# Changing the order of the first loads in an eight-core block of attention-like scan, gated residual and two MLPs

## The chip, the cores and the metric

The kernel runs on all 8 cores of one Trainium2 chip, the same program on each. Its time is the device time of the slowest core, in microseconds (us). Each core has five engines with queues of their own: TensorE (PE, with its weight loads PEld), VectorE (DVE), ScalarE (ACT), GpSimd (POOL) and SyncE (SP), which here issues nearly all DMAs.

## The reference

The input x is 4 sequences of 2048 rows of 256 values. Cut to what matters:

```python
xn   = layernorm(layernorm(x), n1_g, n1_b)
beta = xn @ in_proj_w.T                       # real and imaginary halves, K = 64 each
# per channel k: c[t] = sum over s <= t of (a_k * exp(i f_k))^(t-s) * beta[s]
eig  = coupling applied to c (real and imaginary halves)
x0   = layernorm(x)
x1   = x0 + sigmoid(xn @ gate_w.T + gate_b) * (eig @ out_proj_w.T)
x2   = x1 + silu(layernorm(x1, n2_g, n2_b) @ mlp_w1.T + mlp_b1) @ mlp_w2.T + mlp_b2
x    = x + layernorm(x2)
y    = layernorm(x)
z    = y + 0.5 * (silu((layernorm(y) * g + b) @ dequant(fc1) + fc1_bias) @ dequant(fc2) + fc2_bias)
out  = x + layernorm(z)
```

The sum over s is a recurrence in time, computed by the reference with FFTs over the sequence.

## The kernel before, in words

Each sequence is split in two halves of 1024 rows, so each core has 1024 rows of its own in 4 groups (g = 0 to 3) of 256 rows, two tiles of 128 each. The recurrence of a second half starts from a state that depends on the first half. Every core therefore also loads 1024 rows of "past" (the first half in reverse order, or zeros), in two transfers `past:0` and `past:1` of 512 KB, and computes the state from them: the rows' statistics, a table of powers and angles ("spiral"), the table's four chunks scaled by the rows' factors, and a product of each chunk with its rows.

Before the first row of the MLP, a core does this. VectorE makes the angles and powers, the statistics of x:0 and x:1, and the spiral, then the statistics of the past's second half (`past_stats:0`, L1171), the turned maps (`turn_by_chunk`), `past_variance`, the statistics of x:2 and x:3 and the rotation of beta, and at last `past_dots`. ScalarE makes the sines and the statistics of the past's first half (`past_sums:0`, `past_squares:0`), moves turned rows out of PSUM, scales the four chunks (`scale_spiral`), splits w1 into a high part (`high_wup`), and centres the rows of the input weight (`centre_rows`). GpSimd makes reciprocal roots (`x_factor`, `past_factor`) and, first of all, splits the gate's bias row into three bf16 rows (`split_gate_row:0`, L487 and L490). TensorE makes idle products to begin with, then `beta_bias:0` (L682, wants the input weight `win`), 18 idle products, `turn_x:0` (L601, wants the constants), `gate_product:0` (L651, wants `wgate`, and at its end the three bf16 rows), `beta:0`, `turn_spiral` 0 to 3 (L697, L699), `past_sum` 0 to 3 (L711) with `spiral_total:0` between, `couple:0` (L741, wants the coupling and the output weight), and so on to `up:0`, the first product of the MLP (L567).

The order on each engine is a list written out by hand (LOADS, TENSOR, SCALAR, VECTOR, POOL); each engine runs its list in order, and a step waits on semaphores for what it needs. LOADS is SyncE's list. Each of its steps issues one DMA (L378, L382, L386) on the same queue and waits for nothing, with one exception: `gate_rows:0` waits until GpSimd has split the gate row, then issues three small copies, which put the three bf16 rows on three partitions:

```python
def gate_rows(_):
    sp.wait_ge(gate_row_split, 4)
    for part in range(3):
        load(gate_three[part:part + 1, :], gate_parts[:, part, :], gate_three_in)
```

Sizes: cols 15.5 KB, gate_row 1 KB, win 128, const 256, each x group 256, each past half 512, wgate 256, gain_rows 128, win_rows 256, w1 1024, later_rows 256 (as written), coup 64, wout 128, w2 1024 KB. After LOADS, SyncE loads the quantised weights and scales when their buffers are free.

Of the kernel before, what the change touches and what calls it, by code (L numbers as in the profile page):

```python
# [27 lines left out]
def build(nc, D, K2, M, TOKENS):  # L28
# [41 lines left out]
    with ExitStack() as ctx:  # L70
        def sb(name, shape, dt=F32):
            return ctx.enter_context(nc.sbuf_tensor(name, shape, dt))
# [19 lines left out]
        const = sb("const_sb", [P, 4, P])  # L92
        ident, to_real, to_imag, swap = (const[:, k, :] for k in range(4))
        cols_sb = sb("cols_sb", [P, NCOL])
        gain_rows = sb("gain_rows_sb", [P, D])
        bias_sums = sb("bias_sums", [P, 2, 2])
        later_rows = sb("later_rows_sb", [P, len(LATER_ROWS), D])
        gate_row = sb("gate_row_sb", [1, D])
# [37 lines left out]
        past = sb("past", [P, PT, D])  # L136
        win_rows = sb("win_rows_sb", [P, 2, D])
# [155 lines left out]
        def in_order(text):  # L293

            return [(name, int(n)) for name, n in (step.split(":") for step in text.split())]


        LOADS = in_order("""
            cols:0 x:0 gate_row:0 win:0 const:0 past:0 x:1 wgate:0 x:2 gate_rows:0 past:1 gain_rows:0 win_rows:0
            w1:0 x:3 later_rows:0 coup:0 wout:0 w2:0""")  # L300
        TENSOR = in_order("""
            warm_in_gate:24 beta_bias:0 turn_x:0 gate_product:0 beta:0 turn_spiral:0 turn_spiral:1 turn_spiral:2
# [1249 lines left out]
```

How the kernel before makes its waits and increments, by code:

```python
        @block.sync  # L375
# [12 lines left out]
            def gate_rows(_):  # L388
                sp.wait_ge(gate_row_split, 4)
                for part in range(3):
                    load(gate_three[part:part + 1, :], gate_parts[:, part, :], gate_three_in)
# [6 lines left out]
                        win_rows=lambda _: load(win_rows[:, :, :], win_rows_d, win_rows_in),  # L398
                        gain_rows=lambda _: load(gain_rows[:, :], gain_rows_d, gain_rows_in), gate_rows=gate_rows,
                        wout=lambda _: load(wout_raw[:, :], wout_d, wout_in),
                        coup=lambda _: load(coup[:, :], coup_d, coup_in),
                        w1=lambda _: load(wup_raw, w1_d, w1_in), w2=lambda _: load(wdown_raw, w2_d, w2_in),
                        later_rows=lambda _: load(later_rows[:, :, :], later_rows_d.partition_broadcast(P),
                                                  later_rows_in))
            for name, n in LOADS:
                todo[name](n)
            sp.wait_ge(wup_lod, 4)
            sp.dma_start(fup_raw.bitcast(I32), q1_d).then_inc(q1_in, 16)
            sp.wait_ge(spiral_ps, NCH)
            sp.wait_ge(turn_made, NCH - 1)
            sp.wait_ge(spiral_made, 1)
            sp.dma_start(scales[:, :].rearrange("p (k m) -> p k m", m=M), s1_d.partition_broadcast(P)).then_inc(
                s1_in, 16)
            sp.wait_ge(wdown_lod, 4)
# [78 lines left out]
            def weight_rows(_):  # L494
                pool.wait_ge(gain_rows_in, 16)
                pool.wait_ge(win_rows_in, 16)
```

## Time and profile before

| | us |
|---|---|
| time, median of 3 runs | 149.07 (147.95 to 152.82) |
| time of the profiled execution | 149.04 |
| span of its slowest core (core 5) | 147.0 |
| spans of the 8 cores | 143.9 to 147.0 |

| engine, core 5 | busy us (share of the span) |
|---|---|
| TensorE | 133.8 (91%) |
| VectorE | 100.5 (68%) |
| ScalarE | 97.1 (66%) |
| GpSimd | 98.8 (67%) |

The span runs from the first to the last instruction of a core. Times of rows are counted from the start of that core's span. In a timeline row the columns are start us, duration us, engine, line, operation, tile written <- tiles read, partitions x elements, how many, and in brackets the idle time of the engine before it with what released it. In a row of windows the columns are the window, its length, the busy us of PE, PEld, DVE, ACT and POOL, the granted TensorE clock (1.00 is 2.4 GHz, 0.50 is 1.2 GHz), the busy share of the DMA engines and GB/s. Where a group has rows of several cores, they stand in the order in which its line names the cores. Core 5, the slowest, is the one meant where none is named.

### The profile page before, as it was taken

The numbers are of one execution on the slowest core, as the hardware profiler recorded it, in microseconds if no ns is written. First come the engines' busy times: TensorE is split into PE (matmuls) and PEld (weight loads), VectorE is DVE, ScalarE is ACT, GpSimd is POOL, SyncE is SP. The second block draws the span as 40 slices with busy tenths as digits, with TensorE's granted clock in tenths as the row PEclk, the third lists the DMA queues.
The fourth block names the chain that finished last, engine by engine and source line by source line (L and its number), as shares of the span: only waits on it lengthen the run. The fifth ranks groups of instructions, "written<-read, shape, count | busy, mean of one in ns | idle before, by whom it ended". The sixth has DMA issues, their size and how long they took to land.

```text
span 147.0 us, 2815 instructions; the slowest of 8 cores (143.9 to 147.0 us)
## 1 busy us (share of the span) xinstructions
PE 133.8 (91%) x961; PEld 122.3 (83%) x961; DVE 100.5 (68%) x349; ACT 97.1 (66%) x201; POOL 98.8 (67%) x102
## 2 busy tenths in 40 slices
PE   7977379989799999999999999999999999999950
PEld 5765268867579889999999999988989999999950
DVE  2993499699989489999564979600793508965563
ACT  4078249649569773689888777996526484967810
POOL 2455048905216997598899997999966755388071
PEclk9999978999999999999999999999999999999998
DMA  3784998000490000800600000000000000001032
GB/s 40 222 278 128 298 269 321 7 0 2 154 410 11 0 2 0 283 9 9 276 4 0 0 0 4 0 0 2 0 7 0 0 0 4 0 0 71 0 120 94
DMA packets 3855, 11.13 MB, mean 76 GB/s; under 512 B 641, under 2 KB 1410, under 8 KB 3074
## 3 DMA queue, kind: packets, MB, share of 16 engines
q1 hardware_dynamic: 3698, 10.83, 22.3%
q8 instruction: 7, 0.11, 0.3%
q10 hardware_dynamic: 144, 0.13, 0.3%
q14 instruction: 6, 0.05, 0.2%
HBM read 9.91 MB, written 1.05 MB: 75 GB/s over the span
## 4 chain that ended last, share of the span: by engine, by line
PE 76%; DMA 7%; DVE 5%; POOL 4%; ACT 3%; SPq 2%; issue 2%; DVEq 0%; ACTq 0%; POOLq 0%
PE ps_hid L567 9%; PE ps_hid L569 9%; PE ps_hid L568 9%; PE ps_acc L567 7%; PE ps_acc L568 7%; PE ps_acc L569 7%; DMA past<-x_past 4%; PE ps_gate L651 4%; PE ps_hid L711 3%; PE ps_T L601 3%; PE ps_out L670 3%; DMA gate_row_sb<-gate_row 2%; PE ps_gate L569 2%; PE ps_gate L567 2%; PE ps_gate L568 2%
## 5 line engine op out<-in xcount | busy, mean ns | idle before, releaser
L540 POOL TENSOR_TENSOR hid_lo<-past,hid_hi 128x512 fp32r<-128x512 f32 x30 | 40.6, 1358 | 18.6 <-ACT hid_hi L837 18.1
L1023 ACT ACTIVATE past<-ps_hid,cols_sb 128x256 f32<-128x256 f32 x46 | 19.2, 470 | 11.2 <-PE ps_hid L569 8.8
L837 ACT ACTIVATE hid_hi<-past 128x512 fp32r<-128x512 f32 x31 | 19.6, 632 | 1.0
L567 PE MATMUL ps_acc<-wdown_hi,hid_hi 128*128 128x256 f32 x64 | 18.5, 289 | 0.1
L567 PE MATMUL ps_hid<-x1T_hi,wup_hi 128*128 128x256 f32 x64 | 18.5, 290 | 0.0
L568 PE MATMUL ps_hid<-x1T_lo,wup_hi 128*128 128x256 f32 x64 | 18.0, 282 | 0.0
L569 PE MATMUL ps_hid<-x1T_hi,wup_lo 128*128 128x256 f32 x64 | 18.0, 282 | 0.0
L568 PE MATMUL ps_acc<-wdown_lo,hid_hi 128*128 128x256 f32 x64 | 17.9, 280 | 0.0
L569 PE MATMUL ps_acc<-wdown_hi,hid_lo 128*128 128x256 f32 x64 | 17.9, 280 | 0.0
L567 PEld LDWEIGHTS ps_acc<-wdown_hi,hid_hi 128*128 128x128 f32 x64 | 12.1, 188 | 0.3 <-POOL wdown_lo L512 0.3
L567 PEld LDWEIGHTS ps_hid<-x1T_hi,wup_hi 128*128 128x128 f32 x64 | 12.0, 188 | 0.3 <-issue 0.2
L568 PEld LDWEIGHTS ps_hid<-x1T_lo,wup_hi 128*128 128x128 f32 x64 | 12.1, 188 | 0.0
L568 PEld LDWEIGHTS ps_acc<-wdown_lo,hid_hi 128*128 128x128 f32 x64 | 12.1, 188 | 0.0
L569 PEld LDWEIGHTS ps_acc<-wdown_hi,hid_lo 128*128 128x128 f32 x64 | 12.1, 188 | 0.0
L569 PEld LDWEIGHTS ps_hid<-x1T_hi,wup_lo 128*128 128x128 f32 x64 | 12.1, 188 | 0.0
L1382 DVE SCALAR_TENSOR_TENSOR rows_g<-rows_g,sy_ratio,fc_half 128x256 f32<-128x256 f32 x8 | 5.1, 681 | 9.7 <-POOL fc_half L526 9.6
L837 ACT ACTIVATE past<-ps_T,cols_sb 128x256 f32<-128x256 f32 x16 | 8.1, 556 | 4.2 <-PE ps_T L601 3.6
L1016 ACT ACTIVATE past<-ps_hid,cols_sb 128x512 f32<-128x512 f32 x8 | 5.5, 685 | 7.3 <-PE ps_out L569 5.3
L567 PE MATMUL ps_hid<-x1T_hi,fup_hi 128*128 128x256 f32 x30 | 8.5, 285 | 0.0
L568 PE MATMUL ps_hid<-x1T_lo,fup_hi 128*128 128x256 f32 x30 | 8.5, 282 | 0.0
L569 PE MATMUL ps_hid<-x1T_hi,fup_lo 128*128 128x256 f32 x30 | 8.4, 281 | 0.0
L651 PE MATMUL ps_gate<-wgate_raw,xT 128*128 128x256 f32 x32 | 7.6, 381 | 0.8 <-ACT xT L837 0.8
(262 smaller groups left out, 426.8 us busy)
## 6 DMA issues: line engine op xcount, KB each, us to landing
scales<-s SPq DMA_DIRECT2D x2, 1024.0 KB, 6.2
x_in<-x_own SPq DMA_DIRECT2D x4, 256.0 KB, 6.7
past<-x_past SPq DMA_DIRECT2D x2, 512.0 KB, 6.3
wup_raw<-w SPq DMA_DIRECT2D x1, 1024.0 KB, 9.0
wdown_raw<-w SPq DMA_DIRECT2D x1, 1024.0 KB, 12.2
wup_raw<-q SPq DMA_DIRECT2D x1, 1024.0 KB, 6.1
wdown_raw<-q SPq DMA_DIRECT2D x1, 1024.0 KB, 6.0
out<-rows_g SPq DMA_DIRECT2D x3, 256.0 KB, 2.6
```

What stands on the lines that cost most here:

```text
L540: nc.gpsimd.tensor_tensor(low, plain, high.bitcast(F32), ALU.subtract).then_inc(low_done, 1)
L567: nc.tensor.matmul(dst, w_hi, a_hi, start=start, stop=False, **kw)
L568: nc.tensor.matmul(dst, w_hi, a_lo, start=False, stop=False, **kw)
L569: return nc.tensor.matmul(dst, w_lo, a_hi, start=False, stop=stop, **kw)
L601: last = nc.tensor.transpose(ps_T[:, k, t * P:(t + 1) * P], src[:, t, k * P:(k + 1) * P], ident)
L651: last = nc.tensor.matmul(ps_gate[:, t, :], xT[:, b, c, t * P:(t + 1) * P], wgate_raw[:, c, :], start=(c == 0 and t == 0), stop=False, ski ...
L670: last = nc.tensor.matmul(ps_out[:, t, :], back[:, b, k, t * P:(t + 1) * P], weight[:, :], start=(t == 0 and k == 0), stop=(k == len(parts ...
L711: last = nc.tensor.matmul(ps_past, spiral[c][:, t * P:(t + 1) * P], past[:, c * CT + t, :], start=(c == 0 and t == 0), stop=(c == NCH - 1 ...
L837: return nc.scalar.activation(dst, src, ACT.Identity, scale=scale, bias=bias)
L1016: last = nc.scalar.activation(plain.rearrange("p m n -> p (m n)"), ps_hid[:, q % 2, :, :].rearrange("p m n -> p (m n)"), ACT.Silu, bias=bi ...
L1023: last = nc.scalar.activation(plain[:, h, :], hidden(q, h), ACT.Silu, bias=bias[:, m:m + 1])
L1382: last = nc.vector.scalar_tensor_tensor(out=rows_g[:, g, t, :], in0=rows_g[:, g, t, :], scalar=st_y[g].ratio[:, t:t + 1], in1=fc2_half[:, ...
```

## The change

Only the order of SyncE's first loads is changed; the steps themselves, the waits and the lists of the other engines stay as they are.

```diff
         LOADS = in_order("""
-            cols:0 x:0 gate_row:0 win:0 const:0 past:0 x:1 wgate:0 x:2 gate_rows:0 past:1 gain_rows:0 win_rows:0
+            cols:0 gate_row:0 x:0 const:0 win:0 past:0 x:1 past:1 wgate:0 gate_rows:0 x:2 gain_rows:0 win_rows:0
             w1:0 x:3 later_rows:0 coup:0 wout:0 w2:0""")
```

## Rows read from the trace of the kernel before

**Rows 1.** the chain that ended last, core 5: start us, us, what

```profile
1.62 3.61 DMA gate_row_sb<-gate_row
...
7.89 0.49 POOL gate_parts L487
...
10.25 6.29 DMA past<-x_past
```

**Rows 2.** timeline, VectorE, first statistics of past:1, cores 4, 5, 6

```profile
13.95 0.75 DVE L1171 BATCH_NORM_STATS2 sp_raw<-past 128x6 f32<-128x256 f32 x2 [2.08 <-DMA past<-x_past]
16.56 0.75 DVE L1171 BATCH_NORM_STATS2 sp_raw<-past 128x6 f32<-128x256 f32 x2 [4.09 <-DMA past<-x_past]
14.84 0.75 DVE L1171 BATCH_NORM_STATS2 sp_raw<-past 128x6 f32<-128x256 f32 x2 [2.02 <-DMA past<-x_past]
```

**Rows 3.** timeline of VectorE, core 5, last instruction ahead of that

```profile
12.40 0.08 DVE L1150 DVE_READ_ACCUMULATOR scales<-scales,sin_t 64x1 f32 x1
```

**Rows 4.** timeline of TensorE, first product of the MLP, cores 4, 5

```profile
38.98 0.36 PE L567 MATMUL ps_hid<-x1T_hi,wup_hi 128*128 128x256 f32 x1
42.24 0.36 PE L567 MATMUL ps_hid<-x1T_hi,wup_hi 128*128 128x256 f32 x1
```

**Rows 5.** spans and mean granted clock of the cores

```profile
core 6: 145.2 us, clock 0.997
```

**Rows 6.** windows, cores 5, 4: PE, PEld, DVE, ACT, POOL, clock, DMA, GB/s

```profile
11.00:12.00 1.00, 0.50 (x5) 0.20 (x3) 0.93 (x9) 0.99 (x3) 0.22 (x1) 1.00 0.00 0
12.00:16.00 4.00, 3.56 (x16) 2.50 (x16) 0.46 (x4) 2.09 (x9) 1.92 (x3) 1.00 0.79 193
21.00:23.00 2.00, 1.67 (x4) 1.40 (x5) 1.92 (x14) 1.96 (x8) 1.78 (x2) 0.50 0.91 250
12.00:16.00 4.00, 3.36 (x16) 2.27 (x15) 1.98 (x10) 2.65 (x10) 1.31 (x2) 1.00 0.95 377
```

**Rows 7.** timeline of TensorE, core 4, turned products and past sums

```profile
16.32 0.68 PE L699 MATMUL ps_hid<-scanned,scales 128*128 128x128 f32 x4 [0.96 <-DVE scanned L1164]
...
18.72 1.13 PE L711 MATMUL ps_hid<-past,spiral_tab 128*128 128x256 f32 x4 [0.82 <-ACT spiral_tab L837]
...
20.64 2.84 PE L711 MATMUL ps_hid<-past,spiral_tab 128*128 128x256 f32 x12
```

**Rows 8.** timeline of TensorE, core 5

```profile
6.14 0.38 PE L682 MATMUL ps_acc<-cols_sb,win_raw 128*128 128x2 f32 x2
...
7.19 2.14 PE L580 MATMUL ps_T<-idle_rows 128*128 128x256 bf16 x18
...
12.27 1.97 PE L651 MATMUL ps_gate<-wgate_raw,xT 128*128 128x256 f32 x8 [0.77 <-ACT xT L837]
...
21.33 2.07 PE L711 MATMUL ps_hid<-past,spiral_tab 128*128 128x256 f32 x4 [0.38 <-ACT spiral_tab L837]
```

**Rows 9.** DMA issues, core 5: KB each, us from issue to landing

```profile
cols_sb<-cols SPq DMA_DIRECT2D x1, 15.5 KB, 2.2
const_sb<-const SPq DMA_DIRECT2D x1, 256.0 KB, 5.5
wup_raw<-w SPq DMA_DIRECT2D x1, 1024.0 KB, 9.0
wout_raw<-wout SPq DMA_DIRECT2D x1, 128.0 KB, 10.3
```

**Rows 10.** timeline of SyncE, core 5: start us, us

```profile
2.48 0.42 SPq L386 DMA_DIRECT2D const_sb<-const  x1
...
11.81 0.43 SPq L386 DMA_DIRECT2D wup_raw<-w  x1
...
14.15 0.45 SPq L386 DMA_DIRECT2D wout_raw<-wout  x1
```

**Rows 11.** timelines, core 5: ScalarE, high copy of w1; TensorE, couple

```profile
23.34 2.01 ACT L837 ACTIVATE wup_hi<-wup_raw 128x1024 fp32r<-128x1024 f32 x2
26.74 0.59 PE L741 MATMUL ps_acc<-wout_raw,coup_sb 128*128 128x256 f32 x2
```

## The prediction

> **What bounds the kernel now.** I read the chain of work that ended last first, over its first 60 us on the slowest core [rows 1]. It starts at the load of the gate row, which lands 3.61 us after its issue, goes through GpSimd's split of that row, which ends at 8.38, through SyncE, and into the load of the past's second half, issued at 10.25 and landed 6.29 later, at 16.54. SyncE's queue, not the data, made that load late: `gate_rows:0` waits for the split, and `past:1` stands behind it.
>
> The first statistics of the past's second half, core by core [rows 2], show the cost: VectorE sat idle 4.09 us on core 5, 2.08 on core 4, 2.02 on core 6. On core 5 the step ahead had ended at 12.48 [rows 3]. The wait is on the path to the end: from the start of these statistics to the first MLP product took 38.98 - 13.95 = 25.03 us on core 4 and 42.24 - 16.56 = 25.68 on core 5 [rows 2, 4], and after that product core 5 has 147.0 - 42.24 = 104.8 us left. So a core's span is this start plus 130 us; core 6 gives 145.2 - 14.84 = 130.4 [rows 2, 5]. Core 5's extra 0.65 is TensorE at the lower level, 1.2 GHz: its granted clock was 0.50 from 21 to 23 us [rows 6], and its four first products of the past's sums took 2.07 us where core 4's took 1.13 [rows 7, 8].
>
> **The change, part by part.** `gate_row:0` and `x:0` trade places, so do `const:0` and `win:0`; `past:1` goes from behind `gate_rows:0` to ahead of `wgate:0`, and `gate_rows:0` goes ahead of `x:2`. No instruction and no wait is added. Sums are made against the profiled execution, 149.04 us: 147.0 of span and 2.04 around it. The median of the three runs is 149.07, so both scales are the same.
>
> *Gate row ahead of x.* Its 3.61 us are long because 256 KB stand before it; the columns, first in the queue, took 2.2 [rows 9]. Issued at 1.17 it lands near 3.4, not 5.2. The split then ends near 6.5 and what SyncE issues behind it leaves about 1.8 earlier. x:0 pays: its issue slips by one slot, 0.45; against that, x's first factor no longer stands behind the split on GpSimd. VectorE's loss is between 0 and 0.45; I take 0.1, as the factor regains most.
>
> *The past's second half.* It is issued at about 3.9. Up to and with it 1,937 KB are queued, exactly what now ends with x:2 (512 in place of 256 + 256). On core 5 these had landed by 11.0, since the DMA share is 0.00 from 11 to 12 [rows 6]. VectorE is free at 12.5 + 0.1, so the wait of 4.09 becomes 0. The upper bound: were it to take the 9.0 us of the w1 load [rows 9], it would land at 12.9, a wait of 0.3. Behind it: the gate's weight lands near 11.8 (256 KB more), its product started at 12.27 [rows 8], cover 0.5; the three gate-row pieces near 12.5, wanted after the product, at 14.2; x:2, now behind the wait for the split, is issued 4 us later, at 8.4, lands by 14 and is wanted at 17 (VectorE has 4 us of steps before it). Cost 0; if the 0.5 is gone, TensorE is late by the difference. The Trainium skill (DMA: Bandwidth & Descriptors, Queues, rings and completion order) says that each DMA engine takes descriptors in ring order while the engines finish independently; by that rule each small load is held by the large ones ahead of it. The row agrees: 3.61 us for one KB [rows 1].
>
> *Constants ahead of the input weight.* The weight now lands where the constants did, at 2.48 + 5.5 = 8.0 [rows 9, 10], and not by 6.14. TensorE's queue is in order: bias product and 18 idle products stand before the first turn, and took from 6.14 to 9.33 [rows 8]. From 8.0 they end at 11.2, 0.9 after the turn of x:0 now starts (10.3). ScalarE's move is late by 0.6, the gate product starts at 12.75, and its 3.56 us of products [rows 6] end at 16.3. The next three groups of turned products, 0.5 each from the first of core 4 [rows 7], end at 17.8. The first past sum is wanted at 12.6 + (18.72 - 13.95) = 17.4 [rows 2, 7]. Late by 0.4; on core 4 the sums were done at 20.64 + 2.84 = 23.48, 0.33 before VectorE wanted them, so I take 0, upper bound 0.9. Nobody wants the constants before 9.4, so their own gain is 0.
>
> *Where the stall goes.* The stage moves up by 4 us, the loads behind it by less. The high copy of w1 started at 23.34 without waiting; w1 had landed at 11.81 + 9.0 = 20.8 [rows 9 to 11], and is now wanted at 19.3. The output weight landed at 14.15 + 10.3 = 24.4; `couple:0` started at 26.74 and is wanted at 22.7 [rows 9 to 11]. What brings them forward is only the closed gap of 1 to 1.5 us in the queue. Core 5 moved 193 GB/s from 12 to 16 us, core 4 377 [rows 6]: an odd core's gap was its neighbour's gain. So I give back 0.7 (both 0.5 to 1 late), between 0 and 2.5 (loads not forward at all, and 1 us more). The Trainium skill (same page, Specifications) puts a core's share of HBM at about 358 GB/s; at that rate both would be in time and the 0.7 would fall away, for 145.3. The rows' 193 and 377 average 285, and the sum goes by them.
>
> **Sum.** Core 5: 147.0 - 4.1 (wait) - 0.65 (clock) + 0.1 + 0.7 = 143.05. But the slowest core counts. Core 6 waited only 2.02: 145.2 - 2.0 + 0.1 + 0.7 = 144.0. The landing of the gate row had spread the cores; now they lie together. 144.0 + 2.04 = **146.0 us**.
>
> **Rivals.**
> *All cover holds (A).* No load is late: 145.2 for core 6, 144.5 with the first steps at their best. For it: neither w1 nor the output weight was waited for. Against: 4 us are taken from covers of 2.5 and 2.3.
> *The loads bind (B).* Two neighbouring cores share a rate, and w1, x:3 and the output weight are late by 2 to 2.5: 147.3 to 148. For it: 377 beside 193. Against: the gap is closed.
> *The past still comes late (C).* The change doesn't do what it says: past:1 at 14.5 or later leaves a wait of 2 and gives 148 or more. For it: past:1 took 6.29 even from an empty queue. Against: 1,937 KB were in by 11.0.
> *Slower: the input weight (D).* TensorE idles from 6.3 to 8.0 and may then be put at 1.2 GHz, as on core 5 after idling from 15.8 to 18.9. From 8.0 to the first past sum it has 3.2 + 0.5 + 0.5 (turn, five idle products) + 3.6 + 1.5 = 9.3 us of work; all at the lower level takes 18.6, the first past sum starts at 26.6 instead of 21.33 [rows 8], and the time is 149.04 + 5.3 = 154.3. It decides once 3.6 us of that work run at the lower level, from where it is slower than before. Against: the lower stretch on core 5 cost 0.65; one like it leaves 146.7, one that fell wholly on products 147.6.
>
> **Chances and range.** Forecast (145.2 to 147.0) 0.54; A below that 0.14; B 0.20; C 0.06; D 0.06. The range leaves out A's best end and what is above 148.6: **144.4 to 148.6**. About 2% is what a measurement of this kernel can tell from no change: 146.1 and 152.05. Faster by more: A's 0.14 and some 60% of the forecast, **0.47**; within: the rest of the forecast, B, C and a third of D, **0.49**; slower by more: two thirds of D, **0.04**.
>
> **What would show it.** Right: the first statistics of past:1 start at 11.8 to 13.0 on every core without a wait for the load; the cores' spans lie within 1.5 us; the first MLP product starts at 37.5 to 39; the split of the gate row starts near 3.5; the bias product waits for the input weight until 7 to 8. Wrong: ScalarE waiting for w1, TensorE for the output weight or VectorE for x:3 by over 1 us (B); VectorE waiting for the past (C); a granted clock of 0.50 between 8 and 17 us (D); or a remainder after the first MLP product other than 105 us.

## The result, and the profile after

The changed kernel takes 146.86 us (median of 16 runs, 145.71 to 150.12), the kernel before 149.26 (16 runs beside it, 147.80 to 152.82). The ratio is 0.9884, 95% interval 0.985 to 0.9919: a gain of 1.2%, real, and within the 2% called no change. The forecast was 146.0, range 144.4 to 148.6. Ratios, mean times and median spans leave out slow runs (one die longer than the other at a lower clock, or a time over 1.5% above the kernel's fastest), which leaves only two of six runs for `win_first` and for `past_only`, so that their ratios are weaker, and their traces (147.82 and 149.22 us) are of runs left out.

The profiled execution took 147.88 us, against 149.04. Its cores (span, mean granted clock):

```profile
core 2: 143.0 us, clock 0.987
...
core 4: 144.3 us, clock 0.976
core 5: 145.2 us, clock 0.973
core 6: 142.6 us, clock 0.976
```

All eight lie between 142.6 and 145.2. Core 5 went from 147.0 to 145.2, core 6 from 145.2 [rows 5] to 142.6, and core 4, the fastest before at 143.9, rose to 144.3.

**The aim of the change was reached.** The timeline of VectorE, first statistics of past:1 on cores 4, 5 and 6, answers to [rows 2]:

```profile
12.30 0.75 DVE L1171 BATCH_NORM_STATS2 sp_raw<-past 128x6 f32<-128x256 f32 x2
12.76 0.75 DVE L1171 BATCH_NORM_STATS2 sp_raw<-past 128x6 f32<-128x256 f32 x2
12.28 0.76 DVE L1171 BATCH_NORM_STATS2 sp_raw<-past 128x6 f32<-128x256 f32 x2
```

No row has a bracket: the waits of 2.08, 4.09 and 2.02 us are gone, and the eight cores start within 12.28 to 12.82. Core 5 starts 3.8 us sooner, yet its span is only 1.8 shorter.

**Where the other 2 us went** stands on TensorE, core 5, which answers to [rows 8] and [rows 4]:

```profile
7.64 0.50 PE L682 MATMUL ps_acc<-cols_sb,win_raw 128*128 128x2 f32 x2 [2.23 <-DMA win_raw<-win]
...
9.21 4.02 PE L580 MATMUL ps_T<-idle_rows 128*128 128x256 bf16 x18
13.03 1.06 PE L601 MATMUL ps_T<-const_sb,rows_g 128*128 128x128 f32 x4
...
15.29 1.97 PE L651 MATMUL ps_gate<-wgate_raw,xT 128*128 128x256 f32 x8 [0.38 <-ACT xT L837]
...
20.03 1.03 PE L711 MATMUL ps_hid<-past,spiral_tab 128*128 128x256 f32 x4
...
24.55 0.70 PE L741 MATMUL ps_acc<-wout_raw,coup_sb 128*128 128x256 f32 x2
...
40.10 0.36 PE L567 MATMUL ps_hid<-x1T_hi,wup_hi 128*128 128x256 f32 x1
```

TensorE waits 2.23 us for the input weight, and then its 18 idle products take 4.02 us in place of 2.14 [rows 8]. The turn of x:0 starts at 13.03, when its rows (ready at 10.4) and the constants (landed at 6.9) have long been there. Then everything on this engine up to the first sum of the past (20.03) is late. Core 2, whose weight came almost in time, shows the same steps undelayed:

```profile
6.52 0.35 PE L682 MATMUL ps_acc<-cols_sb,win_raw 128*128 128x2 f32 x2 [0.25 <-DMA win_raw<-win]
...
7.54 2.14 PE L580 MATMUL ps_T<-idle_rows 128*128 128x256 bf16 x18
...
37.65 0.35 PE L567 MATMUL ps_hid<-x1T_hi,wup_hi 128*128 128x256 f32 x1
```

The reason for 4.02 in place of 2.14 is the clock. In windows (the granted clock is the third number from the end), cores 5, 0 and 2:

```profile
8.00:11.00 3.00, 3.00 (x20) 2.45 (x21) 2.86 (x11) 2.37 (x10) 0.71 (x1) 0.50 0.94 285
11.00:15.00 4.00, 3.92 (x20) 2.83 (x18) 3.81 (x22) 1.47 (x5) 2.22 (x3) 0.56 1.03 305
...
8.00:11.00 3.00, 3.00 (x18) 2.23 (x18) 2.86 (x12) 2.81 (x12) 0.25 (x1) 0.50 1.01 311
11.00:15.00 4.00, 3.34 (x24) 2.77 (x22) 3.85 (x22) 2.91 (x10) 2.22 (x3) 1.00 1.00 322
...
8.00:11.00 3.00, 2.25 (x21) 1.85 (x19) 2.87 (x10) 2.52 (x10) 0.57 (x1) 1.00 0.99 292
```

Core 5 was granted 1.2 GHz (0.50) from 7.7 to 14.5 us, with cores 4 and 7 much the same; core 0 from 7.6 to 11.0, and cores 1, 3 and 6 for 3.4 us each, from 9.0, 9.7 and 9.6 on; core 2 not at all. So the cores fall in three classes: undelayed (span 143.0), a short fall (142.6 to 143.5), a long fall (144.3 to 145.2). The long ones set the time; a short one cost little here (core 6, 142.6, has the shortest span of all).

The chain that ended last, core 5, says it in its own way: it no longer passes the gate row and the past, as in [rows 1], but begins

```profile
2.47 5.03 DMA win_raw<-win
7.64 0.50 PE ps_acc L682 x2
8.46 0.51 PE ps_acc L682 x2
9.28 3.96 PE ps_T L580 x18
13.24 0.87 PE ps_T L601 x4
14.13 1.03 ACT xT L837 x2
```

A chain that runs through idle products is a chain through work whose results nobody needs: what binds here is their place in the queue and their speed.

### The profile page after: what moved, and what is told of

It reads as the page before. It is cut to its first block, busy times and chain, and to the rows that moved or that the text cites. A ratio compares the mean times of both kernels' runs of the same rounds, so it can differ in the third digit from the quotient of the medians.

```text
span 144.4 us, 2815 instructions; the slowest of 8 cores (142.6 to 145.2 us)
## 1 busy us (share of the span) xinstructions
PE 134.3 (93%) x961; PEld 122.7 (85%) x961; DVE 101.1 (70%) x349; ACT 96.8 (67%) x201; POOL 98.5 (68%) x102
## 4 chain that ended last, share of the span: by engine, by line
PE 84%; DMA 3%; ACT 3%; DVE 3%; POOL 2%; SPq 1%; issue 1%; DVEq 0%; ACTq 0%
PE ps_hid L567 10%; PE ps_hid L569 9%; PE ps_hid L568 9%; PE ps_acc L567 7%; PE ps_acc L568 7%; PE ps_acc L569 7%; PE ps_gate L651 5%; PE ps_T L601 4%; DMA win_raw<-win 3%; PE ps_T L580 3%; PE ps_out L670 3%; PE ps_hid L711 2%; PE ps_beta L638 2%; PE ps_gate L569 2%; PE ps_gate L568 2%; PE ps_gate L567 2%
## 5 line engine op out<-in xcount | busy, mean ns | idle before, releaser
L567 PEld LDWEIGHTS ps_hid<-x1T_hi,wup_hi 128*128 128x128 f32 x64 | 12.1, 189 | 0.3 <-issue 0.2
L567 PEld LDWEIGHTS ps_acc<-wdown_hi,hid_hi 128*128 128x128 f32 x64 | 12.1, 188 | 0.3 <-POOL wdown_lo L512 0.3
L568 PEld LDWEIGHTS ps_acc<-wdown_lo,hid_hi 128*128 128x128 f32 x64 | 12.1, 188 | 0.0
L569 PEld LDWEIGHTS ps_acc<-wdown_hi,hid_lo 128*128 128x128 f32 x64 | 12.1, 189 | 0.0
L569 PEld LDWEIGHTS ps_hid<-x1T_hi,wup_lo 128*128 128x128 f32 x64 | 12.1, 188 | 0.0
L837 ACT ACTIVATE xT<-ps_T,cols_sb 128x256 f32<-128x256 f32 x8 | 4.1, 558 | 5.8 <-PE ps_T L601 5.8
```

The lines of the kernel that those rows point to most:

```text
L567: nc.tensor.matmul(dst, w_hi, a_hi, start=start, stop=False, **kw)
L568: nc.tensor.matmul(dst, w_hi, a_lo, start=False, stop=False, **kw)
L569: return nc.tensor.matmul(dst, w_lo, a_hi, start=False, stop=stop, **kw)
L837: return nc.scalar.activation(dst, src, ACT.Identity, scale=scale, bias=bias)
```

## Experiments

The theory after the two traces: the removed wait was worth its whole price, and part of it came back because the input weight is late and the clock falls behind the wait (the first MLP product of seven cores is 0.2 to 2.5 us later than core 2's). Rivals: the lateness of the weight itself costs (not the clock); the loads behind the early past cost; or the gain was never there. The diffs are against the changed kernel ("after") where nothing else is said. Every ratio is to runs of before on the same chip; the first four kernels shared one chip, the next three a second, the last three a third.

**win_first: the input weight back ahead of the constants.**

```diff
-cols:0 gate_row:0 x:0 const:0 win:0 past:0 ...
+cols:0 gate_row:0 x:0 win:0 const:0 past:0 ...
```

> The changed kernel with the input weight back ahead of the constants, all else as changed. Theory I (in the changed kernel TensorE waits up to 2.2 us for the input weight and is then granted 1.2 GHz, which makes the first MLP product late by up to 2.5 us, 40.10 on core 5 beside 37.65 on core 2): no granted clock of 0.50 before 15 us, first turn of x:0 near 10.5, first MLP product at 37.5 to 38 on all cores, time about 144.9, ratio to before 0.971. Theory II (the loads behind the past's second half, w1 and the output weight, share bandwidth and bind): still about 146.9, ratio 0.984, with ScalarE or TensorE waiting for them.

Ratio 0.9815 (0.978 to 0.985), mean of two runs 145.6 us; the median of all cores' spans is 142.8, against 143.4 in after. The bias product starts at 5.9 to 6.6, the 18 idle products take 2.14 on seven of eight cores (3.62 on core 1, which had waited 1.34), and the first turn starts at 10.24 to 11.18. Against after's 0.9884 the constants' place costs 0.7%, about 1 us; from the two intervals that is anything from 0.2 to 1.2% (an estimate), and it rests on two runs. Over all six the median is 147.76, and in the trace the late cores are those whose clock fell, so the mean of two may flatter this order. The expected ratio was 0.971, with no fall of the clock before 15 us; neither came. A new wait shows, for the gate's weight, on TensorE of core 0:

```profile
13.37 3.25 PE L651 MATMUL ps_gate<-wgate_raw,xT 128*128 128x256 f32 x8 [1.93 <-DMA wgate_raw<-wgate]
...
39.58 0.35 PE L567 MATMUL ps_hid<-x1T_hi,wup_hi 128*128 128x256 f32 x1
```

The product takes 3.25 instead of 1.97 [rows 8]: the clock fell once more (0.79 on the mean of 12 to 20 us), behind another wait. So it did on cores 5 and 7, and the first MLP product of these three starts at 38.8 to 39.6, where 37.5 to 38 was expected. In after this wait was not seen, since TensorE came later than the weight.

**long_warm: after, with 18 more idle products ahead of the wait for the input weight.**

```diff
-            warm_in_gate:24 beta_bias:0 turn_x:0 ...
+            warm_in_gate:42 beta_bias:0 turn_x:0 ...
```

> The changed kernel with 42 in place of 24 idle products ahead of the bias product, so that TensorE is busy until the input weight has landed (about 7.5 us). The weight is as late as in the changed kernel; only the idling is gone. If the clock is what costs (Ia): no 0.50 in the records before 15 us, the 18 idle products take 2.1 us and not 3.4 to 4.0, first turn at 11.0, first MLP product at 38, time about 145.2. If the lateness of the weight alone costs (Ib): first MLP product at 39 or later on the slow cores, 146.5. Theory II: 146.9.

Ratio 0.9825 (0.976 to 0.989), median span 142.8. This separates the weight's lateness from the clock. TensorE of core 5:

```profile
8.54 0.28 PE L682 MATMUL ps_acc<-cols_sb,win_raw 128*128 128x2 f32 x2
...
9.49 2.14 PE L580 MATMUL ps_T<-idle_rows 128*128 128x256 bf16 x18
11.47 0.60 PE L601 MATMUL ps_T<-const_sb,rows_g 128*128 128x128 f32 x4
...
13.34 1.99 PE L651 MATMUL ps_gate<-wgate_raw,xT 128*128 128x256 f32 x8 [0.72 <-DMA wgate_raw<-wgate]
...
38.55 0.36 PE L567 MATMUL ps_hid<-x1T_hi,wup_hi 128*128 128x256 f32 x1
```

The bias product starts later than in after (8.54 against 7.64), with the loads in the same order, and still the first MLP product starts 1.55 us sooner. The granted clock is 1.00 from 8 to 24 us on all eight cores; core 5's window:

```profile
8.00:24.00 16.00, 14.90 (x106) 12.56 (x103) 14.88 (x80) 12.49 (x38) 9.87 (x11) 1.00 0.91 282
```

The weight's place costs through the clock; kept at 2.4 GHz the change gives what it gives in `win_first`. The traces show this; the times agree but would not show it alone, since the interval of 0.9825 overlaps that of after's 0.9884. The waits that are left are for the gate's weight (0.66 to 1.19 on seven cores) and the output weight (0.2 to 1.2 on five), core 6 the longest:

```profile
23.12 0.70 PE L741 MATMUL ps_acc<-wout_raw,coup_sb 128*128 128x256 f32 x2 [1.19 <-DMA wout_raw<-wout]
```

**past_only: of the change, only past:1 ahead of the gate's weight** (against before).

```diff
-cols:0 x:0 gate_row:0 win:0 const:0 past:0 x:1 wgate:0 x:2 gate_rows:0 past:1 ...
+cols:0 x:0 gate_row:0 win:0 const:0 past:0 x:1 past:1 wgate:0 x:2 gate_rows:0 ...
```

> The kernel before with one move alone: the past's second half ahead of the gate's weight; gate row, x:0, input weight and constants stay where they were, and x:2 stays ahead of the wait for the split. Theory I: VectorE's wait for the past is gone, no fall of the clock before 15 us, first MLP product at 37.4 to 38, time about 144.7, 0.970: the whole gain is in this move and the two others add nothing or take away. Theory II: 146.9 or more. Theory III (an early gate row is worth something by itself): 0.5 to 1 slower than the kernel with the weight first.

Ratio 0.9862 (0.9796 to 0.9929). The past is in time (its statistics start at 11.88 to 12.92, with no wait), but the gate's weight is late by 0.80 to 2.35 us on six of eight cores. Core 7, TensorE and its window:

```profile
14.00 3.78 PE L651 MATMUL ps_gate<-wgate_raw,xT 128*128 128x256 f32 x8 [2.35 <-DMA wgate_raw<-wgate]
...
41.37 0.36 PE L567 MATMUL ps_hid<-x1T_hi,wup_hi 128*128 128x256 f32 x1
```

```profile
13.00:20.00 7.00, 6.00 (x15) 4.06 (x16) 5.41 (x37) 2.11 (x8) 4.83 (x6) 0.51 1.00 313
```

Core 6 waited 1.15 there, kept its clock and reached the MLP at 36.92, the earliest of all; core 7 waited 2.35, lost it and came 4.45 later. Five of the eight cores fell to 1.2 GHz before 15 us, one of them behind a wait of 1.29 for the input weight. The expectation of no fall and 0.970 was wrong: this move alone has its own late weight.

**gate_only: of the change, only the gate row ahead of x:0** (against before).

```diff
-cols:0 x:0 gate_row:0 win:0 ...
+cols:0 gate_row:0 x:0 win:0 ...
```

> The kernel before with the gate row ahead of x:0 alone; the past's second half still stands behind the wait for the split. The split starts at 2.6 to 3.9 instead of 5.4, so past:1 is issued near 6.5 instead of 7 to 10.3 and lands near 13.5 to 14.5. VectorE still waits 1 to 2 us for it, but all cores alike: time about 147.2, 0.986. If what is moved forward only finds the queues full (no idle gap to use), 148 to 149. VectorE's angle steps at 4 to 6 us are slower by up to 0.9 us in all, as GpSimd's split runs beside them.

Ratio 0.9889 (0.9837 to 0.9941), time 146.7: as much as the whole change. VectorE of cores 0 and 2, the least and the most delayed:

```profile
13.46 0.75 DVE L1171 BATCH_NORM_STATS2 sp_raw<-past 128x6 f32<-128x256 f32 x2 [0.44 <-DMA past<-x_past]
...
13.60 0.75 DVE L1171 BATCH_NORM_STATS2 sp_raw<-past 128x6 f32<-128x256 f32 x2 [1.56 <-DMA past<-x_past]
```

Swapping one KB and 256 KB takes away most of the wait (2.02 to 4.09 on the eight cores before), with the past still behind gate_rows:0. What blocked SyncE was the one small load that the split waited for.

**const_only: of the change, only the constants ahead of the input weight** (against before).

```diff
-cols:0 x:0 gate_row:0 win:0 const:0 ...
+cols:0 x:0 gate_row:0 const:0 win:0 ...
```

> The kernel before with the constants ahead of the input weight alone. TensorE waits for the weight until 7 to 8 us. Theory I: the granted clock falls on most cores and the first turn of x:0 is at 11 to 13, but the past's second half still lands at 14 to 16.5, so TensorE's lateness is covered on most cores: time 149 to 150, ratio 1.00 to 1.005. If the constants' place were worth anything, it would be under 149.

Ratio 1.0029 (0.9997 to 1.006). The mechanism is there: five cores waited 1.34 to 2.27 us and had their idle products at 3.55 to 4.02 us. It costs at most 0.6%; VectorE waits for the past until 14.4 to 16.1 anyway. Taken alone, this part looks harmless; its price appears with the cover gone.

**no_past: the other two parts, without the past's move.**

```diff
-cols:0 gate_row:0 x:0 const:0 win:0 past:0 x:1 past:1 wgate:0 gate_rows:0 x:2 ...
+cols:0 gate_row:0 x:0 const:0 win:0 past:0 x:1 wgate:0 gate_rows:0 past:1 x:2 ...
```

> The changed kernel with the past's second half back directly behind the wait for the split, gate row and constants as changed. If the gain of the change comes from the past's move: VectorE waits about 1 to 2 us for it, first MLP product at 39 to 40, time 147.5 or more, slower than the changed kernel. If the fall of the clock already sets the start of the past's sums (17.4 to 20 us), taking the move away costs little: 146.9 to 147.2.

Ratio 0.9927 (0.9891 to 0.9963), core 5:

```profile
7.24 0.35 PE L682 MATMUL ps_acc<-cols_sb,win_raw 128*128 128x2 f32 x2 [1.94 <-DMA win_raw<-win]
...
8.66 4.02 PE L580 MATMUL ps_T<-idle_rows 128*128 128x256 bf16 x18
```

It is 0.4% slower than `gate_only` and than after (the intervals overlap with both). The parts do not add up. Each alone against before, the gate row gives -1.1%, the past's move -1.4% and the constants +0.3%, together -2.2%, where the whole change gives -1.2%. The first two take away the same wait, so that what one gives the other can't give again: on top of the gate row the past's move gives 0.7% (`win_first` against `gate_only`), with the constants moved too 0.4% (after against `no_past`). And the constants cost 0.3% where the past is late, 0.4% with the gate row early (`no_past` against `gate_only`) and 0.7% with both. The 0.3% and the two differences of 0.4% are not clear of noise.

**bias_later: the turn of x:0 ahead of the bias product**, so that nothing but idle work stands before the turn and the weight may be late.

```diff
-            warm_in_gate:24 beta_bias:0 turn_x:0 gate_product:0 ...
+            warm_in_gate:24 turn_x:0 beta_bias:0 gate_product:0 ...
-IDLE = {("turn_x", 0): 18, ...
+IDLE = {("turn_x", 0): 38, ...
```

> The changed kernel with TensorE's bias product behind the first turn, and 38 in place of 18 idle products ahead of that turn, so that TensorE asks for the input weight only after 10.5 us. Loads in the changed order. Theory I: no wait for the weight, no 0.50 before 15 us, first turn at 10.3 to 10.7, first MLP product at 37.6 to 38, time about 144.9: the order of the loads is harmless once nothing early on TensorE wants the weight. Theory II: 146.9.

Ratio 0.9849 (0.9799 to 0.9899), median span 143.0, first turn at 10.03 to 10.64 and first MLP product at 37.33 to 38.27 on all cores. No core waits for the input weight, and the granted clock is 1.00 from 8 to 24 us on all of them. The order of the loads is that of after: the fall came from TensorE's list as much as from SyncE's. The time is less clear than the trace. The mean is 146.1 where 144.9 was expected, and the interval overlaps that of after; the trace is of the fastest run (144.99), while in three of the five a core was at 144.7 to 144.9 and the time 146.6 to 146.8. No trace shows what held those cores up.

**warm_wout: long_warm, with the coupling and the output weight ahead of x:3.**

```diff
-            w1:0 x:3 later_rows:0 coup:0 wout:0 w2:0
+            w1:0 coup:0 wout:0 x:3 later_rows:0 w2:0
```

> The kernel with 42 idle products first (changed order of loads), and with the coupling and the output weight loaded ahead of x:3 and the later rows. There TensorE waited 0.2 to 1.2 us for the output weight on five of eight cores, and the core that waited longest had the latest first MLP product (38.66 beside 37.4). If that wait is on the path, the latest first MLP product is at 37.8 and the time falls by 0.5 to 0.8 us, to about 145.0, ratio 0.977. If it is covered (the state's step waits for VectorE anyway), the ratio stays at 0.982.

Ratio 0.9758 (0.9721 to 0.9794), 145.44 us. The wait is gone; core 6, TensorE:

```profile
22.51 0.59 PE L741 MATMUL ps_acc<-wout_raw,coup_sb 128*128 128x256 f32 x2
```

What this wait cost is not settled: against `long_warm` the ratio is better by 0.7% on another chip, the intervals overlap, and the first MLP product starts in the same stretch (37.54 to 38.60, against 37.41 to 38.66).

**wgate_first: the input weight first, and the gate's weight ahead of past:1.**

```diff
-cols:0 gate_row:0 x:0 const:0 win:0 past:0 x:1 past:1 wgate:0 ...
+cols:0 gate_row:0 x:0 win:0 const:0 past:0 x:1 wgate:0 past:1 ...
```

> The kernel with the input weight ahead of the constants, and the gate's weight again ahead of the past's second half; both still ahead of the wait for the split. With the past first, TensorE waited 0.9 to 1.9 us for the gate's weight on seven cores and three of them fell to 1.2 GHz behind that wait. If that wait is the larger cost: no wait for the weight over 0.5, VectorE waits 0.3 to 1.0 for the past, slowest first MLP product near 38.4, time about 145.2, ratio 0.977. If the past's lateness costs more: ratio 0.986, as with the gate row's move alone.

Ratio 0.9864 (0.9797 to 0.993), mean 147.3. No core waits for the gate's weight and only two for the past (0.22 and 0.55), but the median span is 143.45, against 142.8 in `win_first`, and two cores are late. The expectation had put a ratio of 0.986 down to the past's lateness; the trace shows another reason. Core 0, TensorE and its window:

```profile
24.32 0.70 PE L741 MATMUL ps_acc<-wout_raw,coup_sb 128*128 128x256 f32 x2 [1.61 <-DMA wout_raw<-wout]
...
40.63 0.36 PE L567 MATMUL ps_hid<-x1T_hi,wup_hi 128*128 128x256 f32 x1
```

```profile
26.00:30.00 4.00, 4.00 (x16) 3.17 (x16) 2.91 (x7) 2.63 (x7) 0.16 (x1) 0.57 0.02 6
```

Core 3 was at 0.50 from 13.3 to 20.1 us, from within a wait of 2.42 for ScalarE on, and has the latest first MLP product, 41.55. The wait moved on, and with it the fall.

**best_a: the waits that the runs had shown, dealt with together**: the input weight first, the output weight early, 6 idle products more ahead of the bias product, and the map beta ahead of the gate's product, so that the gate's weight is wanted 1 to 2 us later.

```diff
-cols:0 gate_row:0 x:0 const:0 win:0 ...
-w1:0 x:3 later_rows:0 coup:0 wout:0 w2:0
+cols:0 gate_row:0 x:0 win:0 const:0 ...
+w1:0 coup:0 wout:0 x:3 later_rows:0 w2:0
-warm_in_gate:24 beta_bias:0 turn_x:0 gate_product:0 beta:0
+warm_in_gate:30 beta_bias:0 turn_x:0 beta:0 gate_product:0
-IDLE = {("turn_x", 0): 18, ("gate_product", 0): 5,
+IDLE = {("turn_x", 0): 22, ("beta", 0): 9,
```

> All findings together: input weight ahead of the constants, past's second half early, coupling and output weight ahead of x:3, beta's product ahead of the gate's product on TensorE (so the gate's weight is wanted 1.1 us later), 30 idle products first, 22 ahead of the first turn and 9 ahead of beta's product, so that no wait leaves TensorE idle over 0.7 us. If the theory of waits and clock is whole: no 0.50 before 38 us, first MLP product at 37.3 to 37.8 on all cores, time about 144.6, ratio 0.974. If something else sets the time (x:0 or VectorE's own steps), no better than 0.981.

Ratio 0.9747 (0.9712 to 0.9782), 145.34 us, every one of five runs between 145.09 and 145.54: faster than before by 2.5% and than after by 1.4%, with intervals apart. The slowest core, 4, TensorE:

```profile
7.35 0.35 PE L682 MATMUL ps_acc<-cols_sb,win_raw 128*128 128x2 f32 x2 [1.06 <-DMA win_raw<-win]
...
14.05 1.89 PE L651 MATMUL ps_gate<-wgate_raw,xT 128*128 128x256 f32 x8
...
38.73 0.36 PE L567 MATMUL ps_hid<-x1T_hi,wup_hi 128*128 128x256 f32 x1
```

The spans are 142.6 to 143.6, and no core waits for the gate's or the output weight; core 4 waits 0.5 for w1. The granted clock is 1.00 from 8 to 38 us on all cores, as expected; the first MLP product, said to start at 37.3 to 37.8, starts at 37.8 to 38.7, and the ratio is the one that was said, the time 0.7 above. Over `warm_wout` it gains nothing that can be measured (0.9747 against 0.9758, same chip), so which of its edits counts is open.

## Why the prediction was right, and where it was not

- **The past's wait becomes 0, statistics at 11.8 to 13.0.** Right on all eight cores (12.28 to 12.82). `gate_only` and `past_only` show that either move alone does most of it.
- **The price of this start (130 us behind it).** Right on core 2, where the clock held, and on cores 0 and 6, where it fell for a short time: 143.0 - 12.61 = 130.4, 142.8 - 12.29 = 130.5 and 142.6 - 12.28 = 130.3. On the three cores with a long fall it is 131.9 to 132.4 (core 5: 145.2 - 12.76). The remainder after the first MLP product was to be 105: it is 145.2 - 40.10 = 105.1.
- **Constants ahead of the input weight at 0, upper bound 0.9.** This step failed. The first half of its working held: the bias product started at 6.5 to 7.7 (7 to 8 was said). The second took the 18 idle products at 2.14 us, by a row at 2.4 GHz. They took 2.86 to 4.02 on seven cores, the first turn came at up to 13.03 in place of 11.2, and the first sum of the past at 20.03 on core 5 in place of 17.4 (core 2, without a fall, 17.38). That is 2.6 us, not 0.4. On the time it is about 0.7% or 1 us by `win_first` against after; `long_warm` gives 0.6%, which its interval doesn't tell from 0.
- **Rival D** held this mechanism and its break-even. It got a chance of 0.06, on the ground that one lower stretch on core 5 had cost 0.65. Its small forms are what came, "one like it leaves 146.7, one that fell wholly on products 147.6", beside a median of 146.86 and a profiled execution of 147.88. It decides against the change once 3.6 us of work are lost; core 5 lost 2.6. (By its own 9.3 us of work from 8.0 the break-even is 4.0; 3.6 goes with the 17.8 of the working above it.) The mistake was to treat the fall as a rare mishap beside the forecast, where it belonged inside it, for every core whose TensorE had to wait. The price of 0.65 was low even by the trace of before. There core 7 fell too, behind waits of 1.28 and 0.82; its twelve last products of the past's sums took 4.52 us where core 4's took 2.84 [rows 7], and from its first statistics of past:1 (14.71) to its first MLP product (41.26) it needed 26.55, 1.5 more than core 4. TensorE of core 7 before, and its window:

```profile
21.39 4.52 PE L711 MATMUL ps_hid<-past,spiral_tab 128*128 128x256 f32 x12
22.00:25.00 3.00, 3.00 (x9) 2.34 (x8) 2.43 (x14) 2.50 (x5) 2.63 (x3) 0.50 0.52 216
```

- **Give-back of 0.7 for w1 and the output weight.** Absent in after: no core waits for either. The high copy of w1 started at 19.3 to 21.4 and couple:0 at 22.0 to 24.6. On core 5 TensorE's own lateness hid the output weight, which landed at 12.44 + 12.1 = 24.5. On core 2, which was not late, it was simply in time (10.92 + 10.0 = 20.9, wanted at 21.97). A wait for it (0.2 to 1.2 us) appears on five cores of `long_warm` and three of `win_first`. For w1 there is none even where the clock is kept: in `long_warm` its copy starts at 19.1 to 19.5. So half of the step named a real wait on some cores, and the other half never came.
- **Cover of the gate's weight, 0.5, cost 0.** Held in after: the weight landed at 12.2 on core 2, 0.3 before it was wanted, and at 12.6 on core 5 (11.8 was said), where TensorE was late. With the first turn in time it was gone elsewhere: 0.92 to 1.93 on five cores of `win_first`.
- **The cores within 1.5 us.** Missed: 2.6. The gate row's landing no longer spreads them; the length of the clock's fall does.
- **Gate row.** Issued at 1.17, its split starts at 2.55 to 2.74 on seven cores and 3.93 on core 5 (3.5 was said); before it was 5.36.

The time came out 0.9 us above the number and well inside the range, and the sign was right. Its nearness is in part luck. The gain is 2.4 us by the medians of all runs and 1.2%, or 1.7 us, by the ratio, where 3.1 had been worked out, and the profiled execution took 147.88 us where 146.0 was said. Of the two cores that the sum went through, core 6 was to be the slowest with 144.0 and came to 142.6; core 5 was to have 143.05 and came to 145.2, as the slowest. The sum missed a cost of 1 us and more on the core that counts, and paid for part of it with 0.7 that wasn't due.

## What to carry to other kernels

Before you call a delay on TensorE covered, ask whether the engine idles in it, and price the work behind the wait at the lower clock as well: here waits of 1.0 to 2.2 us made the first sum of the past 0.6 to 2.6 us late. When you take away one long wait, list every load in the order of its slack: in the changed kernel only the wait for the input weight could be seen, and once that was dealt with the gate's weight (up to 1.9 us) and the output weight (up to 1.2) stood behind it. A tiny load that a blocking step needs goes to the very front of the queue; that one swap was worth 1.1% here.

## What the hardware showed beyond that

**A wait and the clock.** In the eight kernels with the same TensorE list (before, after and all experiments but `long_warm`, `bias_later`, `warm_wout` and `best_a`) the wait for the input weight and the idle products behind it can be laid side by side. All 20 waits of 1.21 to 2.27 us had their 18 idle products at 3.19 to 4.02 us. Of five waits from 0.94 to 1.10 four fell (2.86 to 3.79) and one did not. Waits of up to 0.85, and no wait, always gave 2.14. In `best_a`, with 6 idle products more ahead, a wait of 1.17 did not fall. The gate's weight shows that length is not all: behind waits of 1.06 and 1.69 us (`win_first` core 5, `past_only` core 4) the gate's product took 3.46 and 3.60, behind 1.34 and 1.60 (`win_first` core 6, `past_only` core 3) its usual 1.99, and so it did in `warm_wout` behind waits of up to 1.36. The Trainium skill (TensorE: Matmul & The Clock Gate, What's actually happening) says that the gate has two states, 1.2 and 2.4 GHz, and that how busy the engine has been sets which one; the trace of after agrees: from 8 to 11 us core 5, which had just idled 2.23 us, was granted 0.50, and core 2, which had idled 0.25, 1.00.

**GpSimd beside VectorE.** The split of the gate row now runs beside VectorE's angles, and these steps grew. Core 5 after, VectorE:

```profile
4.50 0.72 DVE L1116 TENSOR_SCALAR scales<-gate 128x260 f32<-128x260 f32 x1
...
5.83 0.78 DVE L1118 SCALAR_TENSOR_TENSOR gate<-back,tiny,gate 128x260 f32<-128x260 f32 x1
...
8.16 0.43 DVE L1123 TENSOR_TENSOR spiral_tab<-gate,scales 128x260 f32<-128x260 f32 x1
```

and before:

```profile
4.36 0.30 DVE L1116 TENSOR_SCALAR scales<-gate 128x260 f32<-128x260 f32 x1
...
5.16 0.49 DVE L1118 SCALAR_TENSOR_TENSOR gate<-back,tiny,gate 128x260 f32<-128x260 f32 x1
...
7.28 0.84 DVE L1123 TENSOR_TENSOR spiral_tab<-gate,scales 128x260 f32<-128x260 f32 x1
```

0.30 became 0.72 and 0.49 became 0.78, while L1123, which had run beside the split before, fell from 0.84 to 0.43: the split carries its slowing with it. The Trainium skill (GPSIMD Engine Reference, Specifications) says that GpSimd shares its SBUF interfaces with VectorE, with contention for some kinds of VectorE instruction; the trace agrees, in the steps above. That the split is the cause was read from the overlap and not tried by itself.
